# Two attention layers for four batches: layer by layer over all batches, with side work between score tiles

### What is the reference?

```python
def reference(x, ctx, mask, ...):
    x = layernorm(softmax(mask((x @ Wq) @ (ctx @ Wk).T / 16)) @ (ctx @ Wv) @ Wo + x) * gamma + beta   # 8 heads of 256
    n = ln1(x); x = attn(n, n, q1, k1, v1, o1) + o1_b + x        # 16 heads of 16, 512 keys
    x = attn(ln2(x), ctx, q2, k2, v2, o2) + o2_b + x             # 16 heads of 16, 1601 keys
    h, g = split(ln3(x) @ ff1 + ff1_b)                           # 1024 each
    return (h * gelu(g)) @ ff2 + ff2_b + x
```

### Which lines change?

The batch loop is split into two phases. The first does layer 0 of all four batches, with the projections of the context to values and keys of layer 1; keys (in three bf16 parts), values and the sum before the norm are stored to DRAM for each batch. The second phase is one unrolled sequence of 32 units: the self units of all four batches, then the cross units of all four. The remaining operations of layer 1 (norms, transpositions, projections, output projections, feed-forward) are placed as "side" work at numbered score tiles, on one PSUM bank of their own. Scores have two banks, chunks four, the values one. The division by the sums goes through DRAM: the sums of four units are stored, read back as a dense tile of 128x64, inverted, stored, read back spread over partitions, and GpSimd multiplies. Key stacks are loaded head by head into ten slots, queries into three. The feed-forward weights lie in DRAM during the first phase.

```diff
-OUT_BANKS, V_BANKS = (0, 1, 4, 5), (2, 3, 6, 7)
-def score_bank(unit, n):
-    return (0, 1, 2, 4, 5, 6, 7)[n % 7] if unit % NG == NG - 1 else n % 3
+NS = NB * NG
+NU = 2 * NS
+SCORE_BANKS, VALUE_BANK, CHUNK_BANKS, SIDE_BANK = (0, 1), 3, (2, 4, 5, 6), 7
+KSLOTS, QSLOTS = 10, 3
+SELF_AT = {2: 0, 3: 12}
+CROSS_AT = {0: 25, 1: 42, 2: 60, 3: 74}
+FF_AT = {0: 124, 1: 176, 2: 228}
...
+            def layer0_batch(b, first):
...
+                    dst = stack_kx.rearrange("b (i g) h r d n -> (b i) (g h) r d n", i=2)[bass.ds(b * 2 + i, 1)] \
+                                  .rearrange("o h r d n -> (o h) r d n")
+                    for r0, rn, s0, sn in KRUNS:
+                        for r in range(rn):
+                            sp.dma_start(dst[:, r0 + r], stk[i][:, s0 + r % sn, :]).then_inc(s["kx_stored"], 16)
...
+            def denominators(a):
+                sp.wait_ge(s["pv_free"], NG * (a + 1))
+                sp.dma_start(den_d[a], on[a % 2][DH1::2 * DH1, :, :].rearrange("h g n -> h (g n)")) \
+                  .then_inc(s["den_stored"], 16)
...
 # VectorE
-                def after_group(unit):
-                    dve.wait_ge(s["pv1_done"], b * (NG * (QT + KT)) + pv_before(unit + 1) + 1)
-                    then(dve.reciprocal(rinv[:], ps[:, 3, :]), settled=True)
-                    then(dve.stream_shuffle(rshf[:], rinv[:], [DH1 + i % DH1 for i in range(32)]))
-                    dve.tensor_tensor(on[:, unit % NG, :], ps[:, 3, :], rshf[:], ALU.mult).then_inc(s["o1_free"], 1)
...
+            def unit(u):
+                sent = 0
+                for k in range(tiles_of(u)):
+                    if u + 1 < NU:
+                        goal = chunk_goal(u, k)
+                        for n in range(sent, goal):
+                            chunk_maximum1(u + 1, n)
+                        if sent < goal == chunks_of(u + 1):
+                            maxima1(u + 1)
+                        sent = goal
+                    side(first_place(u) + k)
...
 # TensorE
+            def unit(u):
+                following = u + 1 < NU
+                sent, nk = 0, tiles_of(u)
+                for k in range(nk):
+                    goal = chunk_goal(u, k) if following else 0
+                    for i in range(G):
+                        n = G * (GRP0[u] + k) + i
+                        if k == 0 and i % 2 == 0:
+                            pe.wait_ge(s["m1_rows"], 2 * u + 1 + i // 2)
+                        if n >= SCORE_DEPTH:
+                            pe.wait_ge(s["exp1_done"], n - SCORE_DEPTH + 1)
+                        pe.matmul(bank(SCORE_BANKS[n % SCORE_DEPTH]), ks[0:NSTK, key_slot(u, i), span(P * k, P)],
+                                  qs[0:NSTK, u % QSLOTS, i, :], start=True, stop=True).then_inc(s["qk1_done"], 1)
+                        upto = sent + -(-(goal - sent) // (G - i))
+                        for m in range(sent, upto):
+                            chunk(u + 1, m)
+                        sent = upto
+                    if following and k == nk - 1:
+                        max_rows1(u + 1)
+                    if k:
+                        values1(u, k - 1)
+                    now = first_place(u) + k
+                    for key in side_at(now):
+                        side(key)
...
+                values1(u, nk - 1)
```

More of the change, by code:

```diff
@@ L39 @@
 FF = 4 * D
+FC = FF // P
 EPS = 1e-5
@@ L56 @@
 W_HEAD = 2 + 4 * QT + 1
[L57 to L71, removed]
[L74 to L79 removed]
+DVE_HEAD = 4
@@ new lines, with is_cross, tiles_of, chunks_of @@
+LOOP_TILES = 2 * NG
+NS = NB * NG
+NU = 2 * NS
+def is_cross(u):
+    return u >= NS
+def tiles_of(u):
+    return KT if is_cross(u) else QT
+def chunks_of(u):
+    return G * QT * (4 if is_cross(u) else 1)
+def batch_of(u):
+    return u % NS // NG
+GRP0 = [sum(tiles_of(v) for v in range(u)) for u in range(NU + 1)]
+CH0 = [sum(chunks_of(v) for v in range(u)) for u in range(NU + 1)]
+SLOT0 = [CH0[u] + u for u in range(NU + 1)]
+def chunk_goal(u, k):
+    n = chunks_of(u + 1)
+    return min(n, -(-n * (k + 1) // (tiles_of(u) - 1)))
@@ new lines @@
+SIDE_USE = {key: sum(SIDE_AT[other] == SIDE_AT[key] for other in SIDE[:n]) for n, key in enumerate(SIDE)}
+SPLITS = [key for key in SIDE if key[1][2] in "qkx"]
+SPLIT_INDEX = {key: n for n, key in enumerate(SPLITS)}
+NORMS = sorted(((b, st) for b in range(NB) for st in "abc"), key=lambda key: SIDE_INDEX[key[0], key[1] + ".t0"])
+NORM_INDEX = {key: n for n, key in enumerate(NORMS)}
+LN_OF = {"a": 0, "b": 1, "c": 2}
+STG = 3
+DEN_AT, REC_AT, MULT_AT = {}, {}, {}
+for a in range(2 * NB - 1):
+    p = GRP0[NG * (a + 1)]
+    DEN_AT[a], REC_AT[a], MULT_AT[a] = (p + 1, p + 3, p + 5) if a >= NB - 1 else (p + 1, p + 5, p + 8)
@@ L82, in program, with side_at, first_place @@
+ST_TILE = 16 * 6
+KX_BATCH = 2 * ST_TILE
+def side_at(place):
+    return [key for key in SIDE if PLACE[key] == place]
+def first_place(u):
+    return GRP0[u]
 def program(nc, t, out, scr):
@@ L390, in _ @@
+            denominators(2 * NB - 1)
+            reciprocals(2 * NB - 1)
+            for b in range(NB):
+                if PLACE[b, "c.y1"] + 2 > first_place(NU - 1) + KT - 1:
+                    store_output(b)
+            sp.wait_ge(s["out_stored"], NB * 16)
+            sp.wait_ge(s["w_back"], 32)
         @block.gpsimd
@@ new lines, in _ @@
+            for b in range(2):
+                add_bias(b, "a")
+            for u in range(NU):
+                for k in range(tiles_of(u)):
+                    now = first_place(u) + k
+                    if k == 0 and u + 1 < NU and is_cross(u + 1):
+                        spread_values(u + 1)
+                    for b, st in NORMS:
+                        if PLACE[b, st + ".t0"] == now:
+                            add_bias(b, st)
+                    for a in range(2 * NB - 1):
+                        if MULT_AT[a] == now:
+                            normalise(a)
@@ L819, in _ @@
-                pe.wait_ge(s["ff_act"], (b + 1) * (FF // P))
-                for q in range(QT):
-                    for c in range(FF // P):
-                        mm = pe.matmul(bank(q, D), act[:, c, span(P * q, P)], w2[:, c, :],
-                                       start=(c == 0), stop=(c == FF // P - 1))
-                mm.then_inc(s["ff2_done"], 1)
+                    pe.matmul(o, wkB_lo[:, col], cB2[:, key], start=False, stop=True).then_inc(s["kp_done"], 1)
+                pe.wait_ge(s["ut_done"], b * H0 + H0 + 1)
@@ new lines, in _, with begin_side @@
+                for q in range(QT):
+                    for d in range(BC):
+                        mm = pe.matmul(ps[:, 2 + q // 2, span(D * (q % 2), D)], ut[:, d, span(P * q, P)], wb[:, d, :],
+                                       start=(d == 0), stop=(d == BC - 1))
+                mm.then_inc(s["o0_done"], 1)
+                pe.wait_ge(s["k_r"], b * LOOP_TILES + LOOP_TILES)
+            def begin_side(key):
+                if SIDE_USE[key]:
+                    pe.wait_ge(side_free[SIDE_AT[key]], SIDE_USE[key])
+                return SIDE_AT[key]
@@ new lines, in turn, with wait_turned @@
+            def turn(key):
+                b, name = key
+                o, k = begin_side(key), int(name[3])
+                pe.wait_ge(s["norm_ready"], NORM_INDEX[b, name[0]] + 1)
+                for q in range(QT):
+                    mm = pe.transpose(ps[:, o, span(P * q, P)], xn[:, q, span(P * k, P)], identf[:])
+                mm.then_inc(s["side_full"], 1)
+            def wait_turned(b, st):
+                for k in range(2):
+                    wait_side_free(pe, (b, f"{st}.t{k}"))
@@ new lines, in project, with project_values @@
+            def project(key, w, col):
+                o = begin_side(key)
+                wait_turned(key[0], key[1][0])
+                for k in range(2):
+                    mm = pe.matmul(bank(o), w[:, k, span(col, P)], xt1[:, k, :], start=(k == 0), stop=(k == 1))
+                mm.then_inc(s["side_full"], 1)
+            def project_values(key):
+                o, half = begin_side(key), int(key[1][3])
+                wait_turned(key[0], "a")
+                for q in range(2):
+                    for k in range(2):
+                        mm = pe.matmul(ps[:, o, span(D * q, D)], xt1[:, k, span(P * (2 * half + q), P)], wv1[:, k, :],
+                                       start=(k == 0), stop=(k == 1))
+                mm.then_inc(s["side_full"], 1)
@@ new lines, in side @@
+            def side(key):
+                b, name = key
+                what = name[0:3]
+                if what in ("a.t", "b.t", "c.t"):
+                    turn(key)
+                elif what == "a.q":
+                    project(key, wq1, P * int(name[3]))
+                elif what == "a.k":
+                    project(key, wk1, P * int(name[3]))
+                elif what == "a.v":
+                    project_values(key)
+                elif what == "b.o":
+                    attention_output(key, b, wo1)
```

(151 more changed lines are left out.)

1049 lines of the change are left out of this document (585 added, 464 removed).

### What does the profiler show before the change?

One profiled execution on the slowest core, in us unless ns is written; L12 is line 12 of the kernel. 1 busy time (PEld: TensorE's weight loads), 2 busy tenths in 40 slices (PEclk: granted clock), 3 DMA queues, 4 the chain that ended last, 5 costly groups with the idle time before them and its releaser, 6 DMA issues.

```text
span 3326.7 us, 41727 instructions
## 1 busy us (share of the span) xinstructions
PE 2882.8 (87%) x12388; PEld 1712.0 (51%) x12388; DVE 2270.0 (68%) x3919; ACT 1215.4 (37%) x2228; POOL 359.4 (11%) x252
## 2 busy tenths in 40 slices
PE   4799997789799998778889999768979999977987
PEld 3677762222477775222257777322337777622224
DVE  3798857686378874668638885668835888566862
ACT  0233324256223332416513333333642333242561
POOL 3895000100000000020000000002000000001000
PEclk7899997689889998768989999777988999977898
DMA  7000003311000002223010000321201000033210
GB/s 235 13 3 6 0 3 87 64 36 21 24 13 6 3 1 62 44 48 55 1 33 7 6 0 1 73 56 31 49 1 33 7 6 0 3 87 64 35 21 26
DMA packets 89636, 105.26 MB, mean 32 GB/s; under 512 B 13862, under 2 KB 78187, under 8 KB 89136
## 3 DMA queue, kind: packets, MB, share of 16 engines
q1 hardware_dynamic: 88944, 102.52, 13.3%
q0 software_dynamic: 512, 0.53, 0.1%
HBM read 79.00 MB, written 23.47 MB: 31 GB/s over the span
## 4 chain that ended last, share of the span: by engine, by line
PE 59%; DVE 19%; issue 11%; SPq 4%; DMA 3%; ACT 2%; DVEq 0%; POOL 0%; ACTq 0%; POOLq 0%
DVE nmp L1133 8%; PE ps L816 4%; PE ps L582 3%; PE ps L583 3%; PE ps L611 3%; PE ps L568 3%; PE ps L614 3%; PE ps L615 3%; PE ps L599 3%; PE ps L613 3%; PE ps L612 3%; PE ps L602 3%; PE ps L601 3%; PE ps L603 3%; PE ps L600 3%
## 5 line engine op out<-in xcount | busy, mean ns | idle before, releaser
L896 ACT ACTIVATE pt<-ps 128x512 f32<-128x512 f32 x1088 | 564.7, 605 | 322.3 <-PE ps L754 321.6
L1133 DVE TENSOR_REDUCE nmp<-ps 128x1 f32<-128x401 f32 x1024 | 508.6, 566 | 106.8 <-PE ps L724 104.1
L724 PE MATMUL ps<-ks,qs 96*128 96x401 bf16 (+1 forms) x1280 | 458.3, 415 | 122.2 <-DMA qs<-scr_q 71.0
L840 ACT ACTIVATE pt<-ps 128x512 f32<-128x512 f32 x416 | 248.6, 598 | 854.8 <-PE ps L603 795.2
L754 PE MATMUL ps<-qs,ks 104*128 104x512 bf16 x1088 | 403.2, 418 | 31.2 <-DVE qs L1142 21.8
L1017 DVE TENSOR_TENSOR acc<-acc,pt 128x512 f32<-128x512 f32 x384 | 275.1, 716 | 211.1 <-ACT ph L841 201.9
L773 PE MATMUL ps<-pt,vg 128*32 128x512 f32 x2176 | 319.6, 654 | 42.8 <-DVE on L1150 38.2
L724 PEld LDWEIGHTS ps<-ks,qs 96*128 96x128 bf16 x1280 | 132.0, 105 | 368.2 <-DVE nmp L1133 134.8
L1019 DVE TENSOR_TENSOR pl<-pt,ph 128x512 fp32r<-128x512 f32 x416 | 301.2, 724 | 0.0
L754 PEld LDWEIGHTS ps<-qs,ks 104*128 104x128 bf16 x1088 | 104.1, 102 | 372.2 <-ACT pt L896 208.6
L990 DVE TENSOR_REDUCE nmp<-ps 128x1 f32<-128x402 f32 x512 | 271.2, 567 | 9.2 <-PE ps L583 4.5
(11 more groups left out here) (209 smaller groups left out, 4257.2 us busy)
## 6 DMA issues: line engine op xcount, KB each, us to landing
scr_kx<-stk SPq DMA_DIRECT2D x8, 1201.5 KB, 5.1
ks<-scr_kx SPq DMA_DIRECT2D x96, 100.1 KB, 3.4
ks<-scr_kx SPq DMA_DIRECT2D x96, 100.0 KB, 5.1
abuf<-scr_a SPq DMA_DIRECT2D x34, 256.0 KB, 2.6
ks<-scr_k SPq DMA_DIRECT2D x96, 64.0 KB, 3.1
qs<-scr_q SPq DMA_DIRECT2D x96, 64.0 KB, 2.9
qs<-scr_qx SPq DMA_DIRECT2D x96, 64.0 KB, 2.9
cn<-in_ctx SPq DMA_DIRECT2D x5, 1152.0 KB
```

The source lines that it names most:

```text
L724: pe.matmul(bank(4 + n % 4, kn), qs[p][0:MROW, i, span(P * q, P)], ks[p][0:MROW, i, span(k0, kn)], start=True, stop=True).then_inc(s["w1_f ...
L896: sc.activation(pt[:, n % 8, :], ps[:, score_bank(unit, n), :], ACT.Exp, scale=DH1 ** -0.5) \
L1133: dve.tensor_reduce(dst, ps[:, 4 + n % 4, 0:m], AX.X, ALU.max, negate=True) \
```

### How fast was the old version?

| what | before |
|---|---|
| time, median of 3 runs | 3324.2 us |
| the profiled execution, its own time | 3328.48 us |
| its span in the profile | 3326.7 us |
| granted TensorE clock, mean | 0.885 |
| PE busy (matmuls) | 2882.8 us, 87% |
| DVE (VectorE) busy | 2270.0 us, 68% |
| ACT (ScalarE) busy | 1215.4 us, 37% |
| POOL (GpSimd) busy | 359.4 us, 11% |
| chain that ended last | PE 59%, DVE 19%, issue 11% |

### What was expected?

The prediction took TensorE to bound layer 0 and the cross units, and no engine to bound layer 1 throughout before. Phase one, 1929 us, and phase two, 1155 us, sum to 3084, taken as 3070 us, range 2950 to 3190.

### What happened to the run time?

Run time went down by 8.6%.

The kernel after took 3039.95 us (median of four runs, 3034.11 to 3041.62) against 3324.46 us of the kernel before beside it: a ratio of 0.914, 95% interval 0.9119 to 0.9161, 285 us less. The profiled execution took 3034.11 us, its span is 3032.4 us.

The account below looks back on a forecast made before the run.

Parts of the forecast that it names:

- VectorE loses each group's reciprocal: Phase two: VectorE no longer inverts each group's sums, 10.1 us per three units, nor does what follows; its maxima stay.
- between score tiles instead of standing alone: Phase two: norms, projections and feed-forward fall between score tiles; about 100 us of side matmuls don't hide.
- flat over batches: Phase two: one order running across all batches, so that norms, projections and feed-forward fall between score tiles.
- 393 us of heads and 65 us of the rest a batch: Phase one: unchanged heads plus context projections, output projection and key-store wait; four batches and 97 us start make 1929.
- Phase two, 1155 us: Layer 1 of all batches: units 960 us, side matmuls about 100, opening 50, last feed-forward 45.
- Opening it: Start of phase two: norms, and stacks stored and read back, put at 50 us.
- The last feed-forward: End of phase two: the final feed-forward, put at 45 us.
- My 45 us a cross unit: Phase two: TensorE's floor, 107 us for about 2.6 units, is 41 us; counted as 45 for each of 16.
- 15 us for a self unit: Phase two: a window of 57 us holds nearly four self units, so about 15 us for each of 16.
- the side matmuls: Phase two: matmuls beside the units that don't hide, about 100 us.
- is the floor: Phase two: TensorE sets the least time of a cross unit, 41 us, counted as 45.
- The way to the other side: In-order TensorE with two score banks stalls; 57 us cross units and 80 us key-store waits give about 3340 us; slower: 0.05.

### Why was the prediction right, and where its steps were wrong?

I forecast 3070 us (2950 to 3190) and a gain; 3039.95 us was measured. The gain was looked for in the right place, the stretches of layer 1 that no engine bounds. That the sum (3084 us, from which I took 3070) came so near is luck: layer 0 was put 295 us too high and phase two 243 us too low, and the two errors cancel.

**What made the kernel faster.** The sequence of score tiles in layer 1 no longer stops at its seams, where one unit (the attention of four heads) or one stage ends and the next begins, and TensorE's clock no longer falls behind each stop. In the kernel before, TensorE waited 303 us at these seams: 121.8 us for queries and keys from DRAM, 92.8 for normed rows, 50.2 for the maxima turned into rows, 38.2 for divided values. After, 62 us of these waits are left, most of them in the opening of phase two; waits of scores for exponentials grew from 5.4 to 69.4 us, and some smaller ones came. Over the whole span TensorE's idle time fell by 112 us, and its matmuls, nearly the same ones, were 182 us less busy, since the time at the lower clock went from 765 to 315 us.

Single waits, put back into the new kernel, cost time. Issuing each unit's loads late costs 180 us. Running the chunks (the scores of the next unit, of which VectorE takes the maxima) of six first units alone costs 129 us. Extra work on VectorE, as much as its division was in each unit, costs 156 us. Three chains from norm to stored queries placed between two units cost 23 us. The first three, 465 us by their own prices, cost 356 us together, more than the whole gain. But these are prices in the new kernel and no shares of the gain. The late loads made 144.6 us of waits between units, where the kernel before had 49.4. Some 9 us at each of three cross boundaries of the first units alone come from two score banks, where the kernel before had seven. The extra VectorE work stands behind the first tile's maxima, where the division stood ahead. What share of the 285 us each change has stays open; the waits for the rows of maxima were not put back, and early loads were not tried in the kernel before by themselves.

**The division, "VectorE loses each group's reciprocal".** Taken out of the kernel before by itself it gave 34 us: 38.2 us of waits for divided values went, and 19.3 us of waits for loads came in their place. The trace shows the two side by side at a unit's start. The 156 us of the extra work in the new kernel are a price at another place in VectorE's order; beside late loads it still cost 138 us, so that a load wait hides a division again was not shown there.

**Norms, projections and feed-forward "between score tiles instead of standing alone".** The forecast named this first, and as far as it was tested it is a small part. Three chains of norm and projection are worth 23 us there. The feed-forwards are worth nothing: three groups of four cross units with one take 64 us more each than without side work, and the last one stands alone for 87 us, 279 us together; before, projection and feed-forward took 4 x 68 = 272 us. Loads and clock, which the waits above show to matter, have no term in the sum, and the chunks of first units are in it only as an order that is flat over batches.

**Layer 0: 393 us of heads and 65 us of the rest a batch, 1929 us with the start.** Too high by 295 us: phase one ended at 1634 us. The heads take 346 us in either kernel (some 355 in the first batch). The window that I read as heads ended at 490 us, and the output projection (from 452 us) and the value projections were inside it; I then added them again. What stands beside the heads takes 36 us a batch at full clock.

**Phase two, 1155 us.** Too low by 243 us: it took 1398 us. Opening it took 109 us instead of 50: TensorE waited 33.4 us for the first normed rows, the first half of it while the sum before the norm went to DRAM and back (VectorE waited 16.8 us for that), and 18.9 us for the second, which VectorE norms after the first; the first scores then waited 10.1 us for a load. The last feed-forward took 87 us instead of 45, 18.3 us of it a wait for GpSimd's product with the inverted sums. The units took 1202 us instead of 1060. My 45 us a cross unit was near (41.1 us without side work), and so was 15 us for a self unit (13.6 us in the run that took the chains out of some of them). The mis-sized term is the side matmuls (those of norms, projections and feed-forward), 100 us. Without side work I estimate 15 x 13.6 + 45.5 + 15 x 41.1 + 40 = 906 us for the units, 45.5 us being the self unit with the first cross chunks beside it, and 40 us a cross unit without chunks, both from runs with one thing put back; so the side work costs some 300 us. A group of four cross units with a feed-forward takes 48.2 + 61.5 + 60.5 + 58.2 = 228 us instead of 164: 64 us, hardly less than the 68 us that projection and feed-forward took alone, with TensorE busy 53.5 us of them.

**TensorE "is the floor" of a cross unit.** This holds, but another limit lies right beside it. TensorE is busy 40.0 of 41.1 us, and with three score banks the unit still took 40.8 us. With all chunks taken out and two banks it took about 40 us too: a tile is then a ring of exponentials, value products and the next scores, 2.88 us long, and the chunks fill its gaps (3.16 us a tile). That VectorE had room did not follow from a busy TensorE: it has 0.66 us a tile, not the 4.8 us of a division.

**The way to the other side, two score banks and long stalls, about 3340 us.** Three score banks and three for chunks took 3026.88 us, 13 us less than two and four, so two banks did little harm. VectorE's waits for key stores at the start of a layer-0 batch came to 23.0 us in three batches where 80 were feared.

### What carries over to other kernels?

Look at the seams of a pipeline, the start of each group and of each batch, before the steady part. Put back, loads issued late cost 180 us and first chunks run alone 129 us, while the interleaved feed-forwards gained nothing (279 us after, 272 before). Before you change two waits that stand side by side, expect that removing one alone shows little: without its division the kernel before won 34 us, and half of the 38.2 us that TensorE had waited for it came back as a wait for loads. What a wait costs when it is put back into the new kernel is not what it cost in the old one, so compare TensorE's waits in both traces too. A spread job is free only if each tile has room for its piece: VectorE had 0.66 us in a tile, and work of 4.8 us a unit cost 156 us in one block and 144 us in four pieces. Compare it with the idle time of one tile, not with the share of the span.

The Trainium skill says in "DMA: Bandwidth & Descriptors", section "Rules for kernel authors", to issue a DMA early and to wait on its semaphore late. The trace agrees: with each unit's loads issued late the kernel took 180 us more, 6 us in each of 30 units.

### What did the runs show of the hardware?

A short stop of TensorE cost more than itself. With each unit's loads issued late, TensorE stopped for 5.01 us at a unit's start; the 512-column bf16 score matmul took 0.39 us before the stop, 0.63 us behind it six times in a row, and then 0.40 us again. Four cross units that the kernel after runs at a granted clock of 1.00 ran at 0.90 to 0.95 with one such stop in each. One of them in the kernel after, and then with late loads (start:end, us; busy PE, PEld, DVE, ACT, POOL; clock, DMA, GB/s):

```profile
2221.40:2262.60 41.20, 40.09 (x226) 11.20 (x226) 32.46 (x67) 31.27 (x56) 0.88 (x1) 1.00 0.25 58
```

```profile
2330.00:2377.90 47.90, 42.31 (x225) 12.23 (x224) 33.02 (x67) 31.48 (x56) 0.88 (x1) 0.93 0.20 49
```

In the whole of that kernel TensorE was busy 66 us longer with the same matmuls (2766.8 against 2700.8 us). The levels are the two that the records hold, 1.2 and 2.4 GHz. The Trainium skill, in "TensorE: Matmul & The Clock Gate", section "What's actually happening", calls the throttled clock the default, which activity releases; the rows agree with that, slow behind the stop and fast again after some matmuls.

TensorE's share of busy time hardly tells of it: 89% in the kernel after, 86% with late loads and 88% with the first chunks alone, though these two are 180 and 129 us slower, since a slow matmul counts as busy.
